# Three cross-attentions of 1024 queries over 6404 keys: the copy of each head's sums out of PSUM moves from ScalarE to VectorE

## The diff under test

The copy of `acc` to `acc_s`, 16 in each of the three cross-attentions, leaves the instruction stream of ACT and enters that of DVE. On ACT it stood ahead of the exponential of the operation after the one in which PE summed the head's last tile. On DVE it stands behind all units of maxima that PE issues through that operation (`entries_through(last)`). The semaphores that it waits for and raises are the same.

```diff
-            def take_values(h):
-                act.wait_ge(tile_used, NTILE * (h + 1))
-                if h >= 2:
-                    act.wait_ge(o_stored[h % 2], 16 * (h // 2))
-                act.activation(acc_s[:, h % 2, :], acc[:, 0:QBLOCK], ACT.Copy).then_inc(acc_taken, 1)
-
             for n in range(NOPS):
                 slots = slots_of_op(n)
-                if n >= 1 and tiles_by[n - 1] % NTILE == 0 and tiles_by[n - 1] > (tiles_by[n - 2] if n >= 2 else 0):
-                    take_values(tiles_by[n - 1] // NTILE - 1)
                 act.wait_ge(scores_ready, n + 1)
...
-            for h in range(tiles_by[NOPS - 2] // NTILE, H):
-                take_values(h)
...
+            def take_values(h):
+                dve.wait_ge(tile_used, NTILE * (h + 1))
+                if h >= 2:
+                    dve.wait_ge(o_stored[h % 2], 16 * (h // 2))
+                dve.tensor_copy(acc_s[:, h % 2, :], acc[:, 0:QBLOCK]).then_inc(acc_taken, 1)
+
             dve.memset(acc[:], 0.0).then_inc(acc_zeroed, 1)
             dve.wait_ge(acc_zeroed, 1)
-            for w in range(NENTRY):
-                take_entry(w)
+            w = 0
+            for h in range(H):
+                last = next((n for n in range(NOPS) if tiles_by[n] >= NTILE * (h + 1)), NOPS - 1)
+                while w < entries_through(last):
+                    take_entry(w)
+                    w += 1
+                take_values(h)
```

## The program it belongs to

```python
def cross(x, ctx, Wq, bq, Wk, bk, Wv, bv, Wo, bo):
    q = (x @ Wq + bq).reshape(b, 1024, 16, 8)
    k = (ctx @ Wk + bk).reshape(b, 6404, 16, 8)
    v = (ctx @ Wv + bv).reshape(b, 6404, 16, 8)
    attn = softmax(einsum('bthd,bshd->bhts', q, k) / sqrt(8), axis=-1)
    out = einsum('bhts,bshd->bthd', attn, v).reshape(b, 1024, 128)
    return x + out @ Wo + bo
```

## Where the time went without the edit

| | |
|---|---|
| Median of 3 runs | 4303.85 us (4295.78 to 4309.49) |
| Time of the profiled execution | 4309.49 us, its span 4307.7 us |
| Mean granted TensorE clock | 0.903 |
| PE busy | 3628.7 us (84%) |
| DVE busy | 3387.7 us (79%) |
| ACT busy | 2834.8 us (66%) |
| Reductions of maxima (L1676, DVE) | 2496, 2787.0 us |
| Exponentials (L1655, ACT) | 3231, 2453.0 us |

### Its profile

How to read it: one execution, slowest core, us unless ns; L and a number is a source line. 1 busy time by engine, 2 the same in 40 slices (tenths; PEclk the granted TensorE clock), 3 DMA queues, 4 the chain that set the end, 5 groups by cost and what they waited for, 6 DMA issues and landing times. The chain is left out here.

```text
span 4307.7 us, 85479 instructions
## 1 busy us (share of the span) xinstructions
PE 3628.7 (84%) x35064; PEld 1229.5 (29%) x35126; DVE 3387.7 (79%) x3258; ACT 2834.8 (66%) x4089; POOL 273.8 (6%) x199
## 2 busy tenths in 40 slices
PE   5774699999999747999999996399748999999995
PEld 2541222222222212222222222155322222222221
DVE  4223699999999328999999992599739999999972
ACT  0332188888888722888888886155415888888884
POOL 3001000000000010000000000244310000000000
PEclk9557599999999966999999999699857999999998
DMA  3002201111110031111111101100040111111100
GB/s 99 1 1 62 41 14 27 27 27 23 18 27 15 18 80 23 27 18 23 27 27 25 16 15 33 35 6 5 7 86 12 27 27 27 21 20 27 27 4 21
DMA packets 56290, 114.72 MB, mean 27 GB/s; under 512 B 10592, under 2 KB 46304, under 8 KB 50944
## 3 DMA queue, kind: packets, MB, share of 16 engines
q1 hardware_dynamic: 55936, 109.72, 14.4%
HBM read 84.08 MB, written 25.50 MB: 25 GB/s over the span
## 5 line engine op out<-in xcount | busy, mean ns | idle before, releaser
L1676 DVE TENSOR_REDUCE chunk_max<-max_scores 128x2 f32<-128x988 f32 (+1 forms) x2496 | 2787.0, 1179 | 161.8 <-PE max_scores L1549 122.9
L1655 ACT ACTIVATE probs<-scores 128x512 f32<-128x512 f32 (+1 forms) x3231 | 2453.0, 808 | 472.6 <-PE scores L1575 448.3
L1602 PE MATMUL values_sum<-probs,values 128*9 128x256 f32 x19584 | 1367.1, 381 | 0.0
L1575 PE MATMUL scores<-queries,key_ring 49*128 49x512 bf16 x4800 | 1226.0, 384 | 51.2 <-ACT probs L1655 18.9
L1549 PE MATMUL max_scores<-key_ring,queries 48*128 48x494 bf16 (+1 forms) x4992 | 981.1, 391 | 159.6 <-DVE chunk_max L1676 112.7
L1602 PEld LDWEIGHTS values_sum<-probs,values 128*9 128x9 f32 x19584 | 374.6, 89 | 752.0 <-issue 564.4
L1575 PEld LDWEIGHTS scores<-queries,key_ring 49*128 49x128 bf16 x4800 | 307.3, 94 | 639.0 <-ACT probs L1655 552.2
L1549 PEld LDWEIGHTS max_scores<-key_ring,queries 48*128 48x128 bf16 x4992 | 240.6, 94 | 854.5 <-DVE chunk_max L1676 542.8
L1186 ACT ACTIVATE probs<-scores 128x512 f32<-128x512 f32 x256 | 138.4, 592 | 106.1 <-PE scores L1138 106.1
L1712 DVE RECIPROCAL totals<-totals 128x256 f32<-128x256 f32 x12 | 19.8, 1709 | 211.2 <-DMA sums<-o_whole 211.2
L1212 DVE TENSOR_REDUCE chunk_max<-max_scores 128x1024 f32 (+1 forms) x128 | 154.9, 1213 | 24.8 <-PE max_scores L1094 24.7
(11 more groups left out here) (183 smaller groups left out, 1744.4 us busy)
## 6 DMA issues: line engine op xcount, KB each, us to landing
key_ring<-k_parts SPq DMA_DIRECT2D x96, 300.2 KB
key_ring<-k_parts SPq DMA_DIRECT2D x96, 200.1 KB
k_parts<-k_part SPq DMA_DIRECT2D x108, 128.0 KB, 2.3
key_ring<-k_parts SPq DMA_DIRECT2D x96, 100.1 KB
o_whole<-values_sum_s SPq DMA_DIRECT2D x48, 128.0 KB, 7.9
queries<-q_parts SPq DMA_DIRECT2D x36, 128.0 KB
context<-in_ctx_t SPq DMA_DIRECT2D x1, 3202.0 KB, 17.0
q_parts<-q_part SPq DMA_DIRECT2D x12, 256.0 KB, 2.8
```

Of the source, the lines that this page charges most:

```text
L1575: return pe.matmul(sc[:, g % 3, :], keys(rows, h, P * t, P * (t + 1)), qb[rows, q], start=True, stop=True)
L1602: mm = pe.matmul(acc[32 * b:32 * b + WV, 0:QBLOCK], vb[rows, h, t, :], pr[rows, slot, QBLOCK * (b % 2):QBLOCK * (b % 2 + 1)], start=(t == ...
L1655: act.activation(pr[:, a % RING:a % RING + b - a, :], sc[:, a % 3:a % 3 + b - a, :], ACT.Exp)\
L1676: dve.tensor_reduce(mx[:, h % 2, c, :, j], mxb[:, w % 2, :, 0:width], AX.X, ALU.max)\
```

## On the chip

Slower: a run takes 0.94% more time than it did.

| | before | after |
|---|---|---|
| Median | 4303.81 us | 4345.73 us (4341.44 to 4347.59) |
| Ratio | | 1.0094, 95% interval 1.008 to 1.0108 |
| Span of the profiled execution | 4307.7 us | 4349.1 us |
| DVE busy | 3387.7 us | 3405.6 us |
| ACT busy | 2834.8 us | 2821.1 us |

The medians are of four executions each. Nineteen further executions of the changed kernel lie between 4334.34 and 4355.40 us.

A forecast was written before the change was run, and what follows sets the result against it. The prediction took DVE as the limit. It added 17 us of DVE copy time and 12 us of DVE idle time behind PE's new wait, 29 us in all, for a forecast of 4332 us, range 4312 to 4350 us.

The forecast's parts named there:

- Which engine limits: In a steady stretch of 200 us, DVE sets the pace: busy 193.34 us, against 170.28 us for ACT.
- the relief of ScalarE (ACT): A copy of 386 ns leaves ACT, which has about 30 us idle in 200: gives back almost nothing.
- The copy's own time: On DVE in heads 0 to 13 of each cross-attention: 0.4 us for each copy, 42 x 0.4 = 17 us.
- The new wait: At head boundaries PE stands about 1 us for DVE's copy; DVE idles 0.3 us on average, 42 x 0.3 = 12 us.
- the reading of one boundary between heads: DVE's copy would run from about 654.43 to 654.85 us; PE had started the next head's values at 653.84 us.
- The guess of 0.3 us: DVE's average idle time for each of 42 heads, with one buffered unit of maxima (1.13 us) to live on.
- the two predicted terms: In 42 heads: DVE time for the copy, 17 us, and DVE idle behind PE's wait, 12 us; sum 29 us.
- The strongest way to the other side: PE limits, buffers absorb the copy, ACT's earlier exponentials save 16 us: 4288 us; chance of faster by over 0.3%: 0.05.

## Afterwards

### Why the prediction was right, and where its sum was short

**The main cause.** The kernel became slower by 41.9 us (4303.81 to 4345.73 us, ratio 1.0094, interval 1.008 to 1.0108) because the copy of each head's sums now stands in the queue of VectorE (DVE), the engine that sets the pace, and comes there so late that TensorE (PE) stands for it. The larger part of the loss is the late release, not the copy's own time. It arises in 42 heads, 14 in each of the three cross-attentions; in the other six DVE has no reductions left. In the traces these 42 heads are 43.1 us longer: about 12 us are the copy's own time, about 14 us the wait at full clock, and 17 us slow matmuls where TensorE's granted clock fell in or behind the wait. With the copies on DVE and done one reduction (1.13 us) earlier the kernel took 4321.25 us, 20.8 us more than before. With them one reduction later it took 4447.04 us, 140 us more. With the same copying done on DVE as an extra that nothing waits for, it took 4317.14 us, 16.7 us more.

**Which engine limits.** The prediction took DVE as the limit, since it was busy 193.34 us of 200, and gave no value to the relief of ScalarE (ACT), busy 170.28 us. Right. An extra copy on DVE alone, with ACT's left in place, made each of the 42 heads 0.25 to 0.33 us longer. The real change freed ACT, and no head became shorter by it. A small gain isn't excluded, as no run took the copy off ACT without giving it to DVE.

**The copy's own time.** Predicted 42 x 0.4 = 17 us. In the trace of the run with the extra copy alone it was 12.3 us. One copy takes 416 ns, near the estimate of 0.45 to 0.5 us, but the next reduction starts 0.33 us after the copy's start, and some hundredths of a us of that fall into short waits that DVE had anyway. The estimate went by 1 ns for each element, from two reductions. The Trainium skill, page "VectorE: DVE Perf Modes", section "Why PSUM operands drop a tier", says that f32 read from PSUM goes at the plain rate without a speed-up. The traces agree: DVE's copy of 256 f32 from PSUM took 416 ns and one of 512, in the windowed self-attention, 683 ns, so 1.04 ns for each further element.

**The new wait.** Predicted: PE stands for about 1 us in every head and DVE runs dry (no unit of maxima to reduce) for 0.3 us on average, 12 us in all. The size was right, and the reading of one boundary between heads was right: PE stood 1.06 us there, and DVE was dry for 0.68 us. What is true there isn't true in every head: the boundaries come in threes, with PE standing 1.06, 0.69 and 0.17 us, DVE dry for 0.68, 0.46 and 0 us more, and the head 1.09, 0.69 and 0.09 us longer. The guess of 0.3 us stood for this mix, which the prediction did not work out. The order of the program sets which. In the worst kind (15 of 42) PE issues a unit of maxima behind the head's last tile, the copy has to wait for its reduction, and the next unit comes only behind the next head's first two tiles. At full clock the 42 heads are 26.0 us longer; less the 12.3 us of the copy, 13.7 us are the wait. This split is an estimate. Put in alone, as a mark of 0.06 us on DVE that PE has to wait for, the wait made the kernel 4320.16 us, 19.7 us more than before, and the 42 heads 16.5 us longer at full clock; so copy and wait overlap by about 3 us.

**What the sum left out.** The prediction took the clock as full, because it was 1.00 in the stretch it read, and it stayed 1.00 in all those heads of the kernel before. The sum has no term for its fall. In the changed kernel ten of 42 heads show it fall to 0.50 in PE's wait for the copy or within 0.7 us behind it. PE's next 16 matmuls then take 1.85 instead of 1.05 us, DVE is dry for 1.90 instead of 0.68 us, and the head is 1.4 us longer still (4.4 us in one head). That is 17.1 us of the 43.1 us that the 42 heads lost in the trace, and it is more than the difference between the forecast of 4332 us and the measured 4345.73 us, as the two predicted terms (29 us) measured 26.0 us. The range of 4312 to 4350 us held the time, but by its width: no term of the sum filled its upper part. Two runs bear it out: with the extra copy and no wait no head had a drop; with the copy one reduction later, where PE waits 1.5 to 2.2 us in each head, 32 of 42 had one. A second trace of the changed kernel had nine drops, again at these copies, but partly in other heads. The Trainium skill, page "TensorE: Matmul & The Clock Gate", Part 1, says that the array's clock is gated to one of two rates by how busy it has been; the granted clocks of 0.50 and 1.00 in these traces are the two, and the fall came in or behind PE's stands. Why one stand of 1.06 us is followed by a fall and the next is not stays open.

**The strongest way to the other side.** It had PE as the true limit and ACT's relief as a gain of 16 us. It fell: with DVE made to work, alone, the kernel was slower (ratio 1.0036), which two buffers that absorb a copy would not allow, and with the copy one reduction earlier, where PE doesn't wait for it and ACT is relieved, the kernel is still 20.8 us slower than before. There DVE stands 0.17 and 0.72 us for a head's last tile at two boundaries of three, so in a fixed order of work either of the two engines waits for the other.

### What to carry to other kernels

Before a release of a shared buffer moves to another engine, look at what stands ahead of it in that engine's queue: here one reduction of 1.18 us ahead of a copy of 0.42 us cost more than the copy did. Look at more than one instance of the boundary, since a schedule that repeats every three heads had costs of 1.09, 0.69 and 0.09 us. And where a change adds stands of about a microsecond to a TensorE whose longest stand was half a microsecond, put the clock's fall and the slow matmuls behind it into the sum: it was 17 of 43 us.

### What the runs showed of the hardware

- The granted clock can fall from 1.00 to 0.50 at a single stand of 1.06 us in a TensorE that is otherwise nearly always busy (191.01 of 200 us): at 10 of 15 such stands in one trace of the changed kernel and at 8 of 15 in another. Of the stands of 0.69 us, none of 12 and one of 12 had a fall. With the copy one reduction earlier it fell behind two stands of 0.35 and 0.49 us close together, in 2 of 15 such pairs. In the changed kernel it mostly stayed low for about 3 us, and once for about 10 us (839 to 849 us).
- Longer stands do not always bring more falls: with the copy one reduction later, 13 of 15 stands of 1.49 us had one and 9 of 15 of 2.16 us.
- The cost of a fall for this kernel was 1.4 us where the clock stayed low for about 3 us and 4.4 us for the long one, with the score matmuls at 0.61 instead of 0.38 us.
- A 128 x 256 f32 copy from PSUM took 416 ns on VectorE and 386 ns on ScalarE, but VectorE's next instruction started 0.33 us after the copy's start. A copy of 128 x 512 on VectorE took 683 ns.
